# Attention scores from two fp32r parts, with two heads side by side as row tiles

## The diff under test

Q and K are kept as two fp32r parts instead of three bf16 ones. A head's stack has three 16-row blocks (48 rows) and two rows of maxima; two heads stand side by side, at partitions 0 and 64, and two matmuls in row tiles fill two neighbouring PSUM banks. One reduction then takes the maxima of two heads and one activation the exponentials of two heads (1024 columns). The PSUM banks are dealt out anew: scores in two bank pairs (6-7 and 0-1), maxima of the loop in the pair 2-3, products in 4, everything else in 5; the maxima found ahead use the pair 6-7. The sixteen late pieces are spread over nine steps.

```diff
-STACKED = ((0, 0, 1, 1, 0, 2), (0, 1, 0, 1, 2, 0))
+STACKED = ((0, 0, 1), (0, 1, 0))
 STACK = len(STACKED[0]) * HD
-LEAD = 8
+SIDE = 64
+PAIRS = HEADS // 2
+LEAD = 4
...
-RING = (4, 5, 6)
+RING = (6, 0)
+MAXIMA, PRODUCTS, MISC = 2, 4, 5
+LATE = (2, 2, 1, 2, 1, 2, 2, 2, 2)
...
 def attention_step(E, b, s):
     E.score(b, s, 0)
+    done, now = sum(LATE[:s]), sum(LATE[:s + 1])
+    if now > done:
+        E.late_maxima(b, done)
     E.score(b, s, 1)
-    if s < HEADS - LEAD:
-        E.late_maxima(b, s, 0)
-    E.score(b, s, 2)
...
     if s:
         E.products(b, s - 1)
         if s % G == 0:
             E.group_out(b, s // G - 1)
-    E.score(b, s, 3)
...
+    if now > done + 1:
+        E.late_maxima(b, done + 1)
+    if now > done and now in (8, 16):
+        E.parts(b, 1 + now // 8)
+    if s in (6, 10):
+        E.rows(b, 2 + s // 10, MISC)
...
         E.ffn_high(b, f)
-        if f > 1 and more:
-            lead_piece(E, n, m, (6, 7))
-            m += 1
         E.ffn_low(b, f)
         E.ffn_act(b, f)
         if f > 1 and more:
-            lead_piece(E, n, m, (6, 7))
+            lead_piece(E, n, m, (6,))
             m += 1
         E.ffn_parts(b, f)
         for half in range(2):
             E.ffn_out(b, f - 1, half)
-            if f > 1 and more:
-                lead_piece(E, n, m, (6, 7))
+            if f > 1 and more and half == 0:
+                lead_piece(E, n, m, (6,))
                 m += 1
...
-        if more and 1 <= pair <= 6:
-            for _ in range(2 if pair < 3 else 1):
-                lead_piece(E, n, m, (6, 7))
-                m += 1
+        if more and 1 <= pair <= 4:
+            lead_piece(E, n, m, (6,))
+            m += 1
...
-        QS = sb("QS", [P, HEADS, T], BF16, big)
-        KS = sb("KS", [P, HEADS, T], BF16, big)
+        QS = sb("QS", [P, PAIRS, T], F32R, big)
+        KS = sb("KS", [P, PAIRS, T], F32R, big)
...
# TensorE
+            def two_heads(self, bank, p, lhs, rhs, rows, mine):
+                for i in range(2):
+                    r = SIDE * i
+                    ins = self.mm(psum[:, bank + i, :], lhs[r:r + rows, p, mine], rhs[r:r + rows, p, :], True, True,
+                                  tile_position=(r, 0))
+                return ins
...
# TensorE, lead_maxima
                 else:
-                    e.wait_ge(S["d_lead"], first + m - 1)
-                self.mm(psum[:, bank, :], QS[0:STACK, h, t * P:(t + 1) * P], KS[0:STACK, h, :], True, True).then_inc(S["pe_lead"], 1)
+                    e.wait_ge(S["d_lead"], first + m)
+                self.two_heads(bank, p, QS, KS, STACK, slice(t * P, (t + 1) * P)).then_inc(S["pe_lead"], 1)
...
# TensorE, late_maxima
-                if s:
-                    e.wait_ge(S["d_late"], done - 1)
+                if k:
+                    e.wait_ge(S["d_late"], 16 * b + k)
...
+                self.two_heads(MAXIMA, LEAD + p, QS, KS, STACK, slice(t * P, (t + 1) * P)).then_inc(S["pe_late"], 1)
...
# TensorE, score
+                if at >= 2:
+                    e.wait_ge(S["a_exp"], 2 * STEPS * b + at - 1)
...
+                self.two_heads(RING[j], p, KS, QS, STACK + 2, slice(kc * P, (kc + 1) * P)).then_inc(S["pe_score"], 1)
...
# ScalarE, score
-                e.activation(PR[:, s % 2, j, :], psum[:, bank, :], ACT.Exp, scale=SOFTMAX_SCALE).then_inc(S["a_exp"], 1)
+                e.activation(PR[:, s % 2, 2 * j:2 * j + 2, :], psum[:, RING[j]:RING[j] + 2, :], ACT.Exp, scale=SOFTMAX_SCALE
+                             ).then_inc(S["a_exp"], 1)
...
# ScalarE, qk_parts
-                self.e.activation(QT[:, wq, 0, :], psum[:, bank, :], ACT.Copy).then_inc(S["a_q_hi"], 1)
-                e.wait_ge(S["d_qr"], at + 1)
-                self.e.activation(QT[:, wq, 1, :], QR[:, :], ACT.Copy).then_inc(S["a_q_mid"], 1)
+                e.activation(QT[:, wq, 0, :], psum[:, bank, :], ACT.Copy).then_inc(S["a_q_hi"], 1)
...
# VectorE, qk_parts and qk_low
-                e.tensor_tensor(QR[:, :], psum[:, bank, :], QT[:, wq, 0, :], ALU.subtract).then_inc(S["d_qr"], 1)
-                e.tensor_tensor(QT[:, wq, 2, :], QR[:, :], QT[:, wq, 1, :], ALU.subtract).then_inc(S["d_qlo"], 1)
+                e.tensor_tensor(QT[:, wq, 1, :], psum[:, bank, :], f32(QT[:, wq, 0, :]), ALU.subtract).then_inc(S["d_qlo"], 1)
...
# VectorE, lead_maxima (late_maxima alike)
-                e.tensor_reduce(NM[:, h // G, t:t + 1, h % G], psum[:, bank:bank + 1, :], AX.X, ALU.max,
+                e.tensor_reduce(NM[:, t, 2 * p:2 * p + 2], psum[:, bank:bank + 2, :], AX.X, ALU.max,
                                 negate=True).then_inc(S["d_lead"], 1)
...
# VectorE, parts
-                    ins = e.tensor_copy(NMp[:, :, 0, :], nm)
...
-                        ins = e.tensor_tensor(NMr[:, :, :], nm, NMp[:, :, 0, :], ALU.subtract)
...
-                        ins = e.tensor_copy(NMp[:, :, 1, :], NMr[:, :, :])
...
-                        ins = e.tensor_tensor(NMp[:, :, 2, :], NMr[:, :, :], NMp[:, :, 1, :], ALU.subtract)
+                e.tensor_copy(NMp[:, :, :, 0, :], nm).then_inc(S["d_parts"], 1)
+                e.wait_ge(S["d_parts"], 8 * b + 2 * g + 1)
+                e.tensor_tensor(NMp[:, :, :, 1, :], nm, f32(NMp[:, :, :, 0, :]), ALU.subtract).then_inc(S["d_parts"], 1)
```

More of the change, by code:

```diff
@@ L97, in attention_step @@
     E.score(b, s, 0)
+    done, now = sum(LATE[:s]), sum(LATE[:s + 1])
+    if now > done:
+        E.late_maxima(b, done)
     E.score(b, s, 1)
[L99 to L103 removed]
+    if s in (5, 9, 13):
+        E.group_norm(b, s // G - 1)
     if s:
@@ L137, in lead_piece @@
 def lead_piece(E, n, m, banks):
[L139 to L146, removed]
+    p, t = divmod(m, TT)
+    E.lead_maxima(n, p, t, banks[m % len(banks)])
+    if m == 8:
+        E.parts(n, 0)
+    if m == 9:
+        E.rows(n, 0, banks[m % len(banks)])
 def lead_end(E, n, bank):
@@ L173, in first_batch @@
         E.split(name)
-        for m in range(8 * k, min(8 * k + 8, LEAD * TT)):
-            lead_piece(E, 0, m, tuple(range(8)))
+        for m in range(4 * k, min(4 * k + 4, LEAD * TT)):
+            lead_piece(E, 0, m, (0, 2, 4, 6))
         if k == 4:
-            for part in range(4):
-                E.parts(0, 1, part)
+            E.parts(0, 1)
             lead_end(E, 0, 0)
@@ L186, in one_batch @@
     E.loads(b)
-    for s in range(LEAD):
+    for s in range(9):
         attention_step(E, b, s)
     nn = norm_next(E, n) if more else iter(())
-    for s in range(LEAD, LEAD + 6):
+    for s in range(9, 15):
         attention_step(E, b, s)
         next(nn, None)
-    for s in range(LEAD + 6, STEPS):
-        attention_step(E, b, s)
+    attention_step(E, b, 15)
     if more:
@@ L300, in one_batch @@
     if more:
-        for part in range(4):
-            E.parts(n, 1, part)
+        E.parts(n, 1)
         lead_end(E, n, 6)
@@ L533, in qk_low @@
                 e.wait_ge(S["d_qlo"], 4 * n + 2 * half + wq + 1)
+                if n == 0:
+                    e.wait_ge(S["d_ones"], 1)
                 reach(e, S[f"stack{half}"], 16 * 12 * n)
-                e.dma_start(qk_dram[wq, :, side, :].rearrange("h p t -> p h t"), QT[:, wq, :, :]).then_inc(through, 16)
+                e.dma_start(qk_dram[wq, :, side, :].rearrange("h p t -> p h t"), f32(QT[:, wq, :, :])).then_inc(through, 16)
                 reach(e, S["pe_av"], STEPS * n)
                 e.wait_ge(through, 16 * (2 * n + half + 1))
[L538 to L541, removed]
+                for i in range(2):
+                    for row, part in enumerate(STACKED[wq]):
+                        r = SIDE * i + HD * row
+                        e.dma_start(f32(stack[r:r + HD, 4 * half:4 * half + 4, :]),
+                                    qk_dram[wq, part, side, :].rearrange("(p i r) t -> i r p t", i=2, r=HD)[i]
+                                    ).then_inc(S[f"stack{half}"], 16)
             def rows(self, b, g, bank):
                 self.e.wait_ge(S["a_rows"], 4 * b + g + 1)
-                for part in range(3):
-                    r = STACK + part
-                    self.e.dma_start(QS[r:r + 1, G * g:G * g + G, :], MR[G * part:G * part + G, :]).then_inc(S["maxrow_out"], 16)
+                for i in range(2):
+                    r = SIDE * i + STACK
+                    self.e.dma_start(f32(QS[r:r + 2, 2 * g:2 * g + 2, :]), f32(MR[G * i:G * i + G, :])).then_inc(S["maxrow_out"], 16)
             def l1_store(self, b):
@@ L780, in late_maxima @@
                     e.wait_ge(S["d_hv"], 8 * b)
[L781 to L784, removed]
+                self.two_heads(MAXIMA, LEAD + p, QS, KS, STACK, slice(t * P, (t + 1) * P)).then_inc(S["pe_late"], 1)
             def rows(self, b, g, bank):
                 e = self.e
[L788 to L793, removed]
+                e.wait_ge(S["d_parts"], 8 * b + 2 * g + 2)
+                if g >= 2:
+                    e.wait_ge(S["d_on"], 4 * b + g - 1)
+                elif g == 0:
+                    e.wait_ge(S["d_lead"], LEAD * TT * b + 10)
```

(16 more changed lines are left out.)

188 lines of the change are left out of this document (80 added, 108 removed).

## The program it belongs to

```python
def _attention(x, W_q, W_k, W_v, W_o):        # x: (8, 512, 256), 16 heads of 16
    q, k, v = split(x @ W_q.T), split(x @ W_k.T), split(x @ W_v.T)
    attn = softmax(0.25 * einsum('bnqd,bnkd->bnqk', q, k), axis=-1)
    o = einsum('bnqk,bnkd->bnqd', attn, v)
    return o.transpose(0, 2, 1, 3).reshape(b, l, dm) @ W_o.T
```

## The kernel as it stood

| what | value |
|---|---|
| time, median of 3 runs | 1437.13 us (1432.46 to 1439.36) |
| profiled execution: own time, span | 1429.62 us, 1427.7 us |
| TensorE (PE) busy | 1172.6 us, 82% |
| VectorE (DVE) busy | 938.5 us, 66% |
| ScalarE (ACT) busy | 678.6 us, 48% |
| mean granted TensorE clock | 0.915 of full |
| chain that ended last | PE 55%, DVE 25%, ACT 11%, issue 6% |

### One profiled run, no edit

How to read it: one execution, slowest core, us unless ns; L and a number is a source line. 1 busy time by engine, 2 the same in 40 slices (tenths; PEclk the granted TensorE clock), 3 DMA queues, 4 the chain that set the end, 5 groups by cost and what they waited for, 6 DMA issues and landing times.

```text
span 1427.7 us, 18697 instructions
## 1 busy us (share of the span) xinstructions
PE 1172.6 (82%) x6538; PEld 736.9 (52%) x6538; DVE 938.5 (66%) x1823; ACT 678.6 (48%) x1129; POOL 150.7 (11%) x169
## 2 busy tenths in 40 slices
PE   5369898989898988989898989898898889885532
PEld 4124765267635763476436763576347652664431
DVE  5685675757675776567575767577657754444877
ACT  1346245743575346723574357534672367334220
POOL 1600100010001000010001000100001000101445
PEclk9679998999989998999899999999899989997775
DMA  3930333041312142043304132214103320012411
GB/s 80 274 94 5 80 78 86 11 84 34 69 71 49 35 100 73 1 83 72 90 13 83 35 68 72 60 25 101 73 11 73 79 80 2 17 34 93 134 56 59
DMA packets 73580, 94.23 MB, mean 66 GB/s; under 512 B 8424, under 2 KB 64392, under 8 KB 73232
## 3 DMA queue, kind: packets, MB, share of 16 engines
q1 hardware_dynamic: 71728, 85.69, 24.6%
q0 software_dynamic: 1760, 7.34, 1.7%
HBM read 69.51 MB, written 23.10 MB: 65 GB/s over the span
## 4 chain that ended last, share of the span: by engine, by line
PE 55%; DVE 25%; ACT 11%; issue 6%; DMA 2%; POOL 1%; SPq 0%; POOLq 0%; DVEq 0%; ACTq 0%
PE psum L913 9%; PE psum L851 9%; PE psum L837 8%; PE psum L946 6%; PE psum L783 4%; PE psum L918 4%; DVE NM L1292 3%; PE psum L765 3%; PE psum L962 2%; PE psum L709 2%; DVE HV L1400 2%; ACT HV L1135 2%; ACT PR L1095 2%; ACT Q L1143 2%; PE psum L726 2%
## 5 line engine op out<-in xcount | busy, mean ns | idle before, releaser
L1095 ACT ACTIVATE PR<-psum 128x512 f32<-128x512 f32 x512 | 274.2, 597 | 101.6 <-PE psum L837 99.0
L1292 DVE TENSOR_REDUCE NM<-psum 128x1 f32<-128x512 f32 x256 | 169.3, 683 | 44.4 <-PE psum L765 44.4
L837 PE MATMUL psum<-QS,KS 99*128 99x512 bf16 x512 | 177.6, 407 | 17.3 <-ACT PR L1095 10.6
L1298 DVE TENSOR_REDUCE NM<-psum 128x2 f32<-128x1024 f32 x128 | 152.9, 1222 | 51.8 <-PE psum L783 51.3
L837 PEld LDWEIGHTS psum<-QS,KS 99*128 99x128 bf16 x512 | 48.4, 101 | 189.7 <-ACT PR L1095 137.5
L851 PE MATMUL psum<-PR,VA 128*32 128x512 f32 x1024 | 139.3, 617 | 0.7 <-ACT PR L1095 0.7
L765 PE MATMUL psum<-KS,QS 96*128 96x512 bf16 x256 | 99.6, 408 | 39.9 <-DMA KS<-qk_parts 16.7
L639 POOL TENSOR_SCALAR rms<-ss 128x2 f32<-128x2 f32 x48 | 12.8, 267 | 1130.6 <-DVE ss L1203 1130.0
L1117 ACT ACTIVATE SG<-psum 128x512 f32<-128x512 f32 x64 | 38.2, 597 | 168.1 <-PE psum L918 168.1
L962 PE MATMUL psum<-WUP_high,Hh 128*128 128x512 f32 x256 | 110.1, 430 | 0.1
L962 PE MATMUL psum<-WUP_low,Hh 128*128 128x512 f32 x256 | 103.4, 404 | 0.0
(11 more groups left out here) (199 smaller groups left out, 2541.6 us busy)
## 6 DMA issues: line engine op xcount, KB each, us to landing
HW<-in_hyper SPq DMA_DIRECT2D x32, 512.0 KB, 3.9
qk_parts<-QT SPq DMA_DIRECT2D x32, 384.0 KB, 4.7
QS<-qk_parts SPq DMA_DIRECT2D x96, 128.0 KB, 4.1
KS<-qk_parts SPq DMA_DIRECT2D x96, 128.0 KB, 4.1
XA<-in_x SPq DMA_DIRECT2D x8, 512.0 KB, 4.9
X<-in_x SPq DMA_DIRECT2D x8, 512.0 KB, 3.9
mid<-X SPq DMA_DIRECT2D x8, 512.0 KB, 2.6
x<-mid SPq DMA_DIRECT2D x8, 512.0 KB, 4.8
```

The lines of the kernel that those rows point to most:

```text
L837: self.mm(psum[:, RING[at % 3], :], KS[0:STACK + 3, h, kc * P:(kc + 1) * P], QS[0:STACK + 3, h, :], True, True).then_inc(S["pe_score"], 1)
L1095: e.activation(PR[:, s % 2, j, :], psum[:, bank, :], ACT.Exp, scale=SOFTMAX_SCALE).then_inc(S["a_exp"], 1)
L1292: e.tensor_reduce(NM[:, h // G, t:t + 1, h % G], psum[:, bank:bank + 1, :], AX.X, ALU.max, negate=True).then_inc(S["d_lead"], 1)
L1298: e.tensor_reduce(NM[:, h // G, t:t + 2, h % G], psum[:, t:t + 2, :], AX.X, ALU.max, negate=True).then_inc(S["d_late"], 1)
```

## Forecast, written ahead of the run

Attention was taken as bound by TensorE in its first eight steps, by exponentials in the last eight. Attention -32, feed-forward +34 and the rest -18 sum to -16: 1421 us, range 1388 to 1460.

## Timing with the edit

The kernel now needs 5.6% more time.

The changed kernel takes 1517.02 us (median of 4 runs, 1511.07 to 1519.19) against 1436.51 us before: a ratio of 1.056 (95% interval 1.052 to 1.060), 80 us slower. The forecast was 1421 us, 16 us faster. The profiled execution took 1516.27 us, with a span of 1514.4 us and a mean granted TensorE clock of 0.883 (0.915 before).

A forecast was written before the change was run, and what follows sets the result against it.

The forecast's parts named there:

- the feed-forward part loses by waits: Feed-forward rounds: second product for maxima waits 1.3 us for the reduction; +0.8 in six rounds of seven batches, +34 us.
- two products fewer give back 0.5: Feed-forward round: two products fewer on TensorE were to return 0.5 us against the 1.3 us wait.
- The chain in the attention loop: Attention loop: sixteen rounds of product, reduction and hand-over, 1.75 us each, take 28 us against 25.0 before: +3 us.
- The gain of the later steps: Attention loop: seven later steps, set by two wide exponentials (estimated 1.87 us a step), save 3.6 us.
- Half pace costs 5 us now and perhaps 1.5 after: Attention loop's start: TensorE at half pace costs about 5 us before the change, perhaps 1.5 after: -3.5 us.
- The rival named: Attention loop: TensorE's waits drop its clock to half level, about 4 us more per batch, 1453 us; slower given 0.34.
- The gain outside: Fewer Q/K copies and subtractions, small operations before the maxima row and up-projection pieces: -2.5 us per batch, -18 us.

## Afterwards

### Why the prediction was wrong

The main cause is the single pair of PSUM banks for the maxima, which puts TensorE behind VectorE's reduction: while one pair is reduced, there is no other to fill. The feed-forward part of seven batch elements became 9.3 us longer (33.3 to 42.5), 65 of the 80 us. Three edits that leave the banks as they are, and only move the products for the maxima in the feed-forward part, turn the first group's maxima into rows later, and reduce the loop's maxima one bank at a time, gave 78 us back (1517.0 to 1439.0), with feed-forward parts of 35.4 us; the 2.1 us left there are about the price of the row tile pairs. No run gave the maxima a second pair.

Measured against the forecast, the attention loops are off by 51 us (19 longer instead of 32 shorter), the feed-forward parts by 31 (65 longer instead of 34) and the rest of the batch elements by 15 (3 shorter instead of 18).

- **That the feed-forward part loses by waits was right; its size was not.** The forecast let the second product for the maxima wait 1.3 us in a round, took off 0.5 for two products fewer, and came to +34 us in six rounds of seven batch elements. The wait measured 0.85 us, and with the products moved out of it a round fell from 6.34 to 5.47 us. But the term "two products fewer give back 0.5" had the wrong sign. A lone pair of row tiles between full products costs TensorE 0.63 us, against 0.24 for one bf16 product before, so two pairs cost 0.3 more than four products, and the round stayed 0.35 above the 5.12 before.
- **A whole wait was left out.** The rows of the first group are turned into the bank whose reduction has just begun. TensorE waited 1.53 us there, its clock then went to the half level (1.2 GHz) for some 3.4 us, and the round took 9.85 us. Moved alone to the next round's middle, it took 6.82, and the kernel 24 us less. That the forecast stopped at the regular rounds is the second step that failed.
- **The chain in the attention loop, in which each product for the maxima waits for the reduction before it, was right as a mechanism and sized too small:** 1.75 us forecast for a round, 1.91 measured at the full level (2.4 GHz; 1.23 reduction, 0.68 until the next pair is there). Over sixteen rounds that is 2.6 us a loop; the nine steps that hold them went from 28.8 to 33.2 us, part of it by the clock. With the reduction halved in length, and TensorE's work the same, a loop took 43.9 us instead of 49.3 and the kernel 54 us less.
- **The gain of the later steps came by little more than half.** The last seven steps were to save 3.6 us a loop, from 2.39 to 1.87 us each. They saved 2.1, from 18.2 to 16.1 us in all, which is from 2.6 to 2.3 each. The wide exponentials take 0.94 apiece in a row, as estimated, but ScalarE waits 2.5 us for scores in between and copies a row. The longest wait, 1.4 us, stands before the scores of step 12, whose row of maxima was copied only 2.6 us earlier; no run tried that wait by itself.
- **"Half pace costs 5 us now and perhaps 1.5 after" failed in both halves, and is the largest miss in the loop.** With extra products that keep the full level, a loop of the kernel before fell from 46.9 to 44.8 us, 2.1 us, and one of the changed kernel from 49.3 to 46.5, 2.8 us. The half level lasts longer after the change (13 to 14 us in the loop shown against 6), so this term became a loss of some 0.7 us a loop (up to 1.6, if the extra products in its steps lengthen the 46.5 themselves) instead of a gain of 3.5.
- **The rival named, a clock that falls through the loop, did not happen as told.** The level rises in every loop of the changed kernel, and in one of eight it falls once more. Its price is real, though: with the loop's products for the maxima spread singly over each step, five loops ran at the half level for some 48 us and took 60 to 61 where the others took 48.
- **The gain outside (2.5 us a batch element) was there, under a wait.** Between loop and feed-forward part it shows (-1.2 us); behind the last silu the sixth round of products for the maxima made up for most of it (+0.8). With these products moved alone, this round no longer waits and one of its two pairs stands ahead of that silu; ScalarE's next copy out of PSUM comes 1.2 us earlier, and the rest of a batch element takes 71.5 us, 2.6 less than before. Where the other microsecond of the 2.2 gained by that move lies was not settled.

The change saved busy time on VectorE (35 us) and ScalarE (40 us), and on the path little more than the 2 us of each loop's last steps. Repaired and, in six of eight loops, kept at the full level it reached 1410.8 us, but the kernel before with eleven extra products in each batch element took 1401.0 us.

### What to carry to other kernels

Before two buffers are joined into one wide operation, write down for each engine what it may do while that operation runs: with a single wide buffer, producer and consumer take turns, and every instruction queued ahead of the consumer lengthens the turn. In the attention loop the reduction was as wide before (1.22 us against 1.23); what went was the second pair of banks that TensorE could fill meanwhile. Look for the one-off users of a shared bank too; here turning one group's maxima into rows cost 3 us in each of seven batch elements. A pair of row tiles was cheap behind another pair (0.22 us) and dear alone between full products (0.63), so it is worth trying to group such pairs.

### What the runs showed of the hardware

Idle TensorE time can be worth filling: eleven full products in each batch element, whose results nobody reads, made the kernel before 2.6% faster. They took the half level (in one of them 0.50 for the first 4 us and 0.76 for the next 4) out of the head of six of the seven loops that had it; that is 15 of the 27 us between the two profiled spans. Another 10 lie between the feed-forward parts and the next loops, the stretch in which these products stand.

A high busy share in the profile did not mean the full level. With the loop's products for the maxima spread singly over the steps, TensorE was shown busy 11.5 of 12 us in products of 48 and 50 rows and of 32 columns and stayed at 0.50: three of eight loops came up to the full level after some 13 us, five after some 48. With two full products more at the head of each of four steps, all eight came up after some 13 us. The Trainium skill, page "TensorE: Matmul & The Clock Gate", Part 1, says that the throttled state is the default and that activity releases it; the runs agree as far as this: five loops had a mean granted clock of 0.61 to 0.63 without the added products, and all eight had 0.86 to 0.90 with them.

Two row tiles at partitions 0 and 64 ran side by side (0.22 us for a further pair of 512 columns at the full level), and going into that tiling and out of it cost about 0.4 us.
